# Opening stage of a six-layer decoder: bank waits moved to the engine that empties the bank, and the head-sum chain of each batch one step earlier

## The chip, the cores and the metric

One core of a Trainium2 chip runs the whole program. The metric is device time of one execution in microseconds (us), the median over runs. The engines are named as in the profile: PE (TensorE: matmuls and transposes), DVE (VectorE), ACT (ScalarE), POOL (GpSimd), and SP, which issues the DMAs. Each works through its own queue in order and waits on semaphores for the others.

## The reference

Two decoder layers with a layer norm behind each sublayer, on x of shape 8 x 256 x 512 (8 batches of 256 rows). Only the first two sublayers lie in the stretch that is changed:

```python
x = _layernorm(x + _L0_attn_ref(x, L0_attn_Wqkv, L0_attn_bqkv, L0_attn_Wout, L0_attn_bout), axis=-1)
x = _layernorm(x + _L0_xattn_ref(x, ctx_1024, mask_BxS2_bf1, L0_xattn_Wq, L0_xattn_Wk, L0_xattn_Wv, L0_xattn_Wo), axis=-1)
# then L0_ffn, L1_attn, L1_xattn, L1_ffn, each x = _layernorm(x + f(x))

# inside _L0_attn_ref
qkv = jnp.einsum('bsm,mhd->bshd', x, Wqkv) + bqkv
ob = jnp.einsum('...hqk,...hvd->...hqd', w, vb)
y = jnp.einsum('bshd,hdm->bsm', attn, Wout) + bout
# inside _L0_xattn_ref: 16 query heads of 128, 8 key/value heads, softmax over 256 context rows
attn = jax.nn.softmax(jnp.where(mask, scores, -jnp.inf), axis=-1)
```

In the first sublayer q, k and v are laid out (batch, row, head, dimension), so the attention runs over the 16 heads of each row, in one block. The last einsum sums `w` and `vb` over different indices: a softmax row sums to 1, and what is left is the sum of the values over the heads, the same for each head. So the sublayer is x times the value weights summed over heads (`wv_sum`), times the output weights summed over heads (`wo_sum`), plus biases. This is the head-sum chain. The second sublayer is a full cross attention.

## The kernel before

`opening_stage` computes the first two sublayers for all batches. The cross attention is cut in 32 units (4 quarters of the heads times 8 batches, `UNITS`), each with 4 heads (`PER`), 128 heads in all (`HEADS`). The schedule is written by hand as steps `FIRST` to `LAST`, -9 to 140: every engine loops over the same steps and does, in each, its share of several heads at different stages. In step i PE issues the queries of heads i and i+1 (even i only), the scores of head i-1, then the uses of the bank pair `a_ps` listed in `uses[i]`, then the outputs of head i-4 and, in odd steps, the projections of heads i-7 and i-6.

`a_ps` holds two banks, and the uses take them in turn: use n writes bank n % 2 and must wait until use n-2 has been emptied (`a_bank`). The kinds of use, and who empties them:

- `p` (transposed softmax of a head), `k`, `v` (keys and values of a unit): ACT copies the high part (`high`, counted in `a_hi`), DVE then subtracts it from the bank for the low part (`low`, counted in `a_out`).
- `x0`, `x` (transposes of a batch's rows before and after the first norm, two each) and `v0` (first values): ACT alone copies them. DVE waits for ACT's copy and counts `a_out` without work of its own.
- `y0` (two outputs of the head-sum chain) and `sum`: DVE alone.

All waits for a free bank are on `a_out`, which DVE counts in the order of uses.

The head-sum chain of batch b is `x0` (step 4b-9), `v0` (4b-8), `y0` (4b-7). POOL's `add_bias(b)` adds the bias to x once `x0` is transposed; DVE adds `y0` to x, takes row statistics (`normalise` part 0), POOL refines the inverse root (`finish_root`), and DVE scales the rows (`normalise` part 2, line 101). The scaled rows are transposed as `x` in step 4b-3, ACT makes the high part of xT and DVE subtracts for the low part in step 4b-2 (L814), and unit b begins its queries in step 4b. On DVE each step runs in this order:

```python
minima of head i-1 (L755)            # waits for the scores
low part of the queries (L760)       # even steps
normalise p of head i-2 (L765, L768)
for use in uses[i]: low(use)         # L699, L709
low part of o (L777)                 # odd steps, waits for ACT
add y_ps to x (L786)                 # steps 4n+2
normalise(b, part)                   # first norm: steps 4b-7, 4b-6, 4b-5
masks; low part of xT (L814); low parts of weights (L818)
```

On POOL each step runs `add_bias`, `finish_root`, `split_context` (high and low part of a unit's context). Lines of use: L442 transposes `x0` and `x`, L452 `v0`, L458 `y0`, L469 `k`, L481 `v`, L491 `p`, L508 queries, L525 scores, L540 outputs, L558 projections.

Of the kernel before, what the change touches and what calls it, by code (L numbers as in the profile page):

```python
# [17 lines left out]
QT = S // P  # L18
# [186 lines left out]
def opening_stage(core, wv, wo, bv, bo, x_in, xwq, xwk, xwv, xwo, ctx_T, mask_rows, kept, landing, load_ahead):  # L205
# [8 lines left out]
    PASSES = ((0, 0), (0, 1), (1, 0))  # L214
    PR = 3
    PARTS = 10
    FIRST, LAST = -9, HEADS + 12
    with ExitStack() as ctx:
        m = Room(nc, ctx, "s1")
        bias = m.sb("bias", [P, B, S])  # L220
# [58 lines left out]
            uses[PER * u].append(("v", u, 0))  # L279
        for b in range(B):  # L280
            for q in range(QT):
                uses[PER * b - 9].append(("x0", b, q))
                uses[PER * b - 7].append(("y0", b, q))
                uses[PER * b - 3].append(("x", b, q))
            uses[PER * b - 8].append(("v0", b, 0))
        uses[FIRST].append(("sum", 0, 0))
        order = [use for i in steps for use in uses[i]]
        a_at = {use: n for n, use in enumerate(order)}
        hi_at = {use: n for n, use in enumerate(u for u in order if u[0] in ("p", "k", "v", "x0", "v0", "x"))}

        parts = {i: [] for i in steps}
        for g in range(QUARTERS):
# [19 lines left out]
        @block.sync  # L312
        def _(sp):
            def context(u):
                if u:

                    sp.wait_ge(c_lo, u)
                sp.dma_start(c_in[:, :, :], ctx_T[:, :, u % B * S:(u % B + 1) * S]).then_inc(c_full, 16)

            def heads_in(g, of):  # L320
                if of == "kv":
                    sp.dma_start(raw("k", CK), xwk[:, :, 256 * g:256 * (g + 1)]).then_inc(raw_kv, 16)
                    sp.dma_start(raw("v", CK), xwv[:, :, 256 * g:256 * (g + 1)]).then_inc(raw_kv, 16)
                elif of == "q":
                    sp.dma_start(raw("q", DK), xwq[:, :, 512 * g:512 * (g + 1)]).then_inc(raw_q, 16)
                else:
                    sp.dma_start(raw("o", PER), xwo[:, PER * g:PER * (g + 1), :]).then_inc(raw_o, 16)

            sp.dma_start(core.x[:, 0:QT, :], x_in[:, 0:QT, :]).then_inc(x_first, 16)
            sp.dma_start(wo_sb, wo).then_inc(wo_full, 16)  # L330
            sp.dma_start(core.x[:, 8:12, :], wv).then_inc(s0_full, 16)
            sp.dma_start(bv_sb[...], bv).then_inc(s0_full, 16)
            sp.dma_start(bo_sb[...], bo).then_inc(s0_full, 16)
            context(0)
            heads_in(0, "kv")
            heads_in(0, "q")
            sp.dma_start(core.x[:, QT:2 * QT, :], x_in[:, QT:2 * QT, :]).then_inc(x_second, 16)
            sp.dma_start(seen[:, :, :], mask_rows.unsqueeze(0).broadcast_to([P, B, S])).then_inc(seen_full, 16)
            sp.dma_start(core.x[:, 2 * QT:4 * QT, :], x_in[:, 2 * QT:4 * QT, :]).then_inc(x_third, 16)
            heads_in(0, "o")  # L340

            sp.wait_ge(summed, 3)
            sp.wait_ge(a_full, a_at["sum", 0, 0] + 1)
            sp.dma_start(core.x[:, 4 * QT:, :], x_in[:, 4 * QT:, :]).then_inc(x_rest, 16)
            context(1)
            for u in range(UNITS):
                g = u // B
                if u < B:

                    sp.wait_ge(a_out, a_at["x", u, QT - 1] + 1)  # L350
                    sp.dma_start(kept[u], x_raw[:, :, :].rearrange("p k s -> p (k s)")).then_inc(x_kept, 16)
                if u + 2 < UNITS:
                    context(u + 2)
                if u % B == 2 and g + 1 < QUARTERS:

                    sp.wait_ge(w_lo, (g + 1) * PARTS)
                    for of in ("kv", "q", "o"):
                        heads_in(g + 1, of)
                if B <= u + 1 < UNITS:

                    sp.wait_ge(x_lo, u + 1)
                    if u + 1 == B:
                        sp.wait_ge(x_kept, B * 16)
                    sp.dma_start(x_raw[:, :, :].rearrange("p k s -> p (k s)"), kept[(u + 1) % B]).then_inc(x_back, 16)
                if u == UNITS - B + 2:

                    sp.wait_ge(w_lo, QUARTERS * PARTS)
                    load_ahead(sp)

        @block.gpsimd  # L370
        def _(pool):
            for tile, value in ((core.ident, 0.0), (core.identb, 0.0), (core.ones, 1.0), (bv_sum, 0.0)):
                pool.memset(tile[...], value).then_inc(zeroed, 1)
            pool.wait_ge(zeroed, 4)
            for t in (core.ident, core.identb):
                pool.affine_select(out=t[:, :], in_=t[:, :], compare_op=ALU.not_equal, fill=1.0,
                                   base=0, pattern=[[-1, P]], channel_multiplier=1).then_inc(consts, 1)

            def add_bias(b):
                if b == 0:  # L380
                    pool.wait_ge(s0_full, 3 * 16)

                pool.wait_ge(a_full, a_at["x0", b, QT - 1] + 1)
                xb = core.x[:, b * QT:(b + 1) * QT, :]
                pool.tensor_tensor(xb, xb, bo_sb[:, :].unsqueeze(1).broadcast_to([P, QT, D]), ALU.add).then_inc(bo_in, 1)

            def split_context(u):
                pool.wait_ge(c_full, (u + 1) * 16)
                if u >= 2:

                    pool.wait_ge(a_full, a_at["v", u - 2, 0] + 1)
                high, low = cT[:, u % 2, 0, :, :], cT[:, u % 2, 1, :, :]
                pool.tensor_copy(high, c_in[:, :, :]).then_inc(c_hi, 1)
                pool.wait_ge(c_hi, u + 1)
                pool.tensor_tensor(low, c_in[:, :, :], high.bitcast(F32), ALU.subtract).then_inc(c_lo, 1)

            root = Steps(pool, root_steps, ROOT_STEPS)

            def finish_root(b):

                pool.wait_ge(first_steps, b * FIRST_STEPS + FIRST_STEPS - 1)
                root.round(b)
                root_refine(root, pool, w["var"][:, :], w["rstd"][:, :], w["nt"][:, :])
                root.end()

            for i in steps:
                for use in uses[i]:
                    if use[0] == "x0" and use[2] == QT - 1:
                        add_bias(use[1])
                for b in range(B):  # L410
                    if i == PER * b - 6:
                        finish_root(b)
                if (i + 3) % PER == 0 and 0 <= (i + 3) // PER < UNITS:
                    split_context((i + 3) // PER)

        @block.tensor
        def _(pe):
            def a_bank(use):
                n = a_at[use]
                if n >= 2:  # L420

                    pe.wait_ge(a_out, n - 1)
                return a_ps[:, n % 2, :]

            def summed_rows(use):
# [18 lines left out]

            def first_values(use, b):

                pe.wait_ge(a_out, a_at["x0", b, QT - 1] + 1)
                if b == 0:
                    pe.wait_ge(summed, 3)
                t = a_bank(use)  # L450
# [3 lines left out]

            def first_output(use, b, q):

                pe.wait_ge(a_out, a_at["v0", b, 0] + 1)
                pe.matmul(a_bank(use), vT[:, q * P:(q + 1) * P], wo_sum[:, :], start=True, stop=True).then_inc(a_full, 1)  # L458

            def keys(use, u):  # L460
# [51 lines left out]
            def scores(h):  # L512
                u = h // PER
                if h % PER == 0:

                    pe.wait_ge(a_out, a_at["k", u, 0] + 1)
                if h % 2 == 0:

                    pe.wait_ge(q_out, h // 2 + 1)
# [9 lines left out]
            def outputs(h):  # L529
                u, j = h // PER, h % PER // 2  # L530

                pe.wait_ge(a_out, a_at["p", h, 0] + 1)
                if h % PER == 0:
                    pe.wait_ge(a_out, a_at["v", u, 0] + 1)
                if h % 2 == 0 and h:

                    pe.wait_ge(o_out, h // 2)
# [141 lines left out]
        def _(dve):  # L679
# [3 lines left out]
            def low(use):  # L683
# [13 lines left out]
                    of, to = t.rearrange("p (k n) -> p k n", k=QT), v[:, n % 2, :, :, :]  # L697
                if kind in ("p", "k", "v"):
                    dve.tensor_tensor(to[:, 1], of, to[:, 0].bitcast(F32), ALU.subtract).then_inc(a_out, 1)  # L699
                elif kind in ("x0", "x", "v0"):  # L700

                    if at:
                        dve.wait_ge(a_out, at)
                    dve.sem_inc(a_out, 1)
                elif kind == "y0":
                    if q == 0:
                        dve.wait_ge(bo_in, n + 1)
# [38 lines left out]
            for i in steps:  # L746
# [22 lines left out]
                                               some[:, h // PER % B:h // PER % B + 1], ALU.mult, ALU.mult)  # L769
                    ts.then_inc(p_full, 1)  # L770
                for use in uses[i]:
                    low(use)
                if i % 2 and 4 <= i < HEADS + 4:
                    pair = (i - 4) // 2
                    two = slice(2 * pair % 4, 2 * pair % 4 + 2)
# [4 lines left out]
                if i >= 10 and u < UNITS:  # L780
# [6 lines left out]
                    if u >= UNITS - B and part_of < LN_PARTS:  # L787
                        if part_of == 0:
                            dve.wait_ge(y_out, (u + 1) * QT)
                        normalise(b, part_of, B + b)  # L790
                for b in range(B):
                    if i == PER * b - 7:
                        dve.wait_ge(a_out, a_at["y0", b, QT - 1] + 1)
                        normalise(b, 0, b)
                    if i == PER * b - 6:
                        normalise(b, 1, b)
                    if i == PER * b - 5:
                        normalise(b, 2, b)
                        dve.sem_inc(x_norm, 1)
                if 0 <= i + 3 < B:  # L800
# [1697 lines left out]
```

## Time and profile before

| what | value |
|---|---|
| median of 3 runs | 2926.22 us (2924.99 to 2927.89) |
| the profiled execution, its time | 2924.51 us |
| its span | 2922.7 us |
| PE busy | 2475.3 us (85%) |
| DVE busy | 1802.4 us (62%) |
| ACT busy | 1264.8 us (43%) |
| POOL busy | 297.9 us (10%) |
| mean granted clock of PE | 0.948 |

The span is what the trace covers, from the first to the last instruction; the time of the same execution is 1.8 us longer. Busy time is the time in which an engine has an instruction running. The granted clock is given as a share of full speed, 2.4 GHz.

### The profile page before, as it was taken

What the parts mean: (1) busy time and instruction counts of PE and PEld (TensorE: products, weight loads), DVE (VectorE), ACT (ScalarE), POOL (GpSimd) and SP (SyncE); (2) the same over time, 40 slices, a digit from 0 to 9 for tenths busy, and PEclk for the clock granted to TensorE, in tenths of its full rate; (3) what the DMA queues carried; (4) which work ended last, traced back from release to release, by engine and by line L of the source; (5) the groups of instructions that cost most, each with busy time, mean ns of one, the idle gap of its engine ahead of it and who ended that gap; (6) DMA issues with size and microseconds to landing.
All of it is one profiled execution on the core that took longest, in us unless ns stands there. A gap on an engine that the chain in (4) does not pass through costs nothing. (4 is left out here: it accounts for less than half of the span.)

```text
span 2922.7 us, 46388 instructions
## 1 busy us (share of the span) xinstructions
PE 2475.3 (85%) x15730; PEld 1911.1 (65%) x15746; DVE 1802.4 (62%) x5199; ACT 1264.8 (43%) x2994; POOL 297.9 (10%) x535
## 2 busy tenths in 40 slices
PE   5889999999983999799999999995888888874664
PEld 3668999999863999476677766763655555541332
DVE  5656767667775566445445544454666666657886
ACT  2334545444433222244444444452544444436563
POOL 3211001000000000000000000002111111102220
PEclk8999999999996999999999999997999999996887
DMA  4101211212005000000000000001000000003001
GB/s 155 59 24 36 77 33 37 69 39 75 30 1 217 0 0 0 2 1 0 0 1 0 0 1 0 0 1 51 5 4 4 4 4 4 4 1 133 0 0 58
DMA packets 41151, 82.45 MB, mean 28 GB/s; under 512 B 4528, under 2 KB 17840, under 8 KB 39856
## 3 DMA queue, kind: packets, MB, share of 16 engines
q1 hardware_dynamic: 41008, 80.70, 7.8%
q8 instruction: 70, 1.15, 0.2%
q14 instruction: 73, 0.60, 0.1%
HBM read 72.30 MB, written 8.39 MB: 28 GB/s over the span
## 5 line engine op out<-in xcount | busy, mean ns | idle before, releaser
L1990 DVE TENSOR_REDUCE s_nmax<-s_a_ps 128x2 f32<-128x512 f32 x256 | 174.2, 686 | 195.1 <-PE s_a_ps L1772 188.1
L647 ACT ACTIVATE s_p<-s_ms,s_nmax 128x256 f32<-128x256 f32 x256 | 128.5, 503 | 194.4 <-DVE s_nmax L755 194.4
L755 DVE CUSTOM_DVE_ANT_0 s_ms<-s_s_ps,s_bias 128x256 f32<-128x256 f32 x256 | 98.1, 421 | 179.5 <-PE s_s_ps L525 179.0
L1375 ACT ACTIVATE l_wo_w<-l_wo_w,s_nmax 128x128 f32<-128x128 f32 (+1 forms) x256 | 114.4, 447 | 199.2 <-DVE s_nmax L1471 198.4
L508 PE MATMUL s_q_ps<-s_xT,s_wh 128*128 128x256 f32 x1024 | 189.9, 286 | 0.0
L1215 PE MATMUL s_s_ps<-l_wqb_w,s_lT 128*128 128x512 f32 x384 | 175.9, 597 | 16.5 <-DVE l_wo_w L1441 15.8
L914 PE MATMUL s_h_ps<-s_xh,s_t 128*128 128x256 f32 x704 | 173.3, 285 | 9.4 <-DVE s_xl L1002 9.4
L1886 ACT ACTIVATE s_pT<-s_s_ps 128x512 f32<-128x512 f32 x256 | 151.6, 606 | 59.7 <-PE s_s_ps L1785 57.6
L558 PE MATMUL s_y_ps<-s_wh,s_oT 128*128 128x512 f32 x512 | 175.6, 404 | 0.0
L914 PE MATMUL s_h_ps<-s_xl,s_t 128*128 128x256 f32 x704 | 172.7, 284 | 0.0
L508 PEld LDWEIGHTS s_q_ps<-s_xT,s_wh 128*128 128x128 f32 x1024 | 165.7, 194 | 6.0 <-issue 0.5
L1772 PE MATMUL s_a_ps<-s_kTz,s_qTx 128*128 128x256 f32 x512 | 137.2, 351 | 33.3 <-DVE s_nmax L1990 31.8
L1471 DVE CUSTOM_DVE_ANT_0 l_wo_w<-s_s_ps,s_bias 128x128 f32<-128x128 f32 (+1 forms) x256 | 80.9, 354 | 115.8 <-PE s_s_ps L1256 113.5
L508 PE MATMUL s_q_ps<-s_xT,s_wl 128*128 128x256 f32 x512 | 145.9, 285 | 0.0
L914 PEld LDWEIGHTS s_h_ps<-s_xh,s_t 128*128 128x128 f32 x704 | 135.2, 192 | 14.9 <-issue 11.2
L1772 PEld LDWEIGHTS s_a_ps<-s_kTz,s_qTx 128*128 128x128 f32 x512 | 83.7, 193 | 88.9 <-issue 44.8
L914 PEld LDWEIGHTS s_h_ps<-s_xl,s_t 128*128 128x128 f32 x704 | 135.2, 192 | 2.5
L642 ACT CAST s_qT<-s_q_ps 128x512 fp32r<-128x512 f32 x64 | 37.7, 589 | 213.0 <-PE s_q_ps L508 213.0
L1215 PEld LDWEIGHTS s_s_ps<-l_wqb_w,s_lT 128*128 128x128 f32 x384 | 71.0, 190 | 90.0 <-issue 65.1
L1456 DVE COPY l_wo_w<-s_s_ps 128x128 f32<-128x128 f32 x64 | 18.7, 292 | 179.1 <-PE s_s_ps L1215 175.5
L525 PE MATMUL s_s_ps<-s_kT,s_qT 128*128 128x256 f32 x768 | 117.2, 289 | 14.0 <-DVE s_qT L760 13.4
L965 ACT ACTIVATE s_u<-s_h_ps,s_scale 128x256 f32<-128x256 f32 x88 | 41.9, 477 | 200.1 <-PE s_h_ps L914 197.7
(304 smaller groups left out, 6713.2 us busy)
## 6 DMA issues: line engine op xcount, KB each, us to landing
s_x_raw<-kept SPq DMA_DIRECT2D x24, 512.0 KB, 3.3
s_c_in<-in_ctx_T SPq DMA_DIRECT2D x32, 256.0 KB, 2.8
l_wqb_w<-in_l_xwq SPq DMA_DIRECT2D x4, 1024.0 KB, 7.5
l_wqb_w<-in_l_xwo SPq DMA_DIRECT2D x4, 1024.0 KB, 10.0
kept<-s_x_raw SPq DMA_DIRECT2D x8, 512.0 KB, 2.7
l_wo_w<-in_l_wo SPq DMA_DIRECT2D x1, 4096.0 KB, 14.8
s_raw<-in_l_w1T SPq DMA_DIRECT2D x2, 2048.0 KB, 10.1
s_raw<-in_l_w2T SPq DMA_DIRECT2D x2, 2048.0 KB, 21.8
```

Of the source, the lines that this page charges most:

```text
L508: mm = pe.matmul(q_ps[:, j % 2 * S:(j % 2 + 1) * S], weight(of, "q", k, slice(j * HD, (j + 1) * HD)), xT[:, u % 2, by, k, :], start=(k == ...
L525: mm = pe.matmul(s_ps[:, h % 2, q * S:(q + 1) * S], qT[:, of, h % 4, q * P:(q + 1) * P], kT[:, u % 2, by, h % PER // 2, :], start=(n == 0) ...
L558: mm = pe.matmul(y_ps[:, q, :], oT[:, of, h % 4, q * P:(q + 1) * P], weight(by, "o", j, slice(0, D)), start=(j == 0 and n == 0), stop=(j = ...
L647: act.activation(p[:, h % PR, q, :], ms[:, h % 2, q, :], ACT.Exp, scale=-1.0, bias=nmax[:, h % PR, q:q + 1], accum_out=den[:, h % PR, q:q ...
L755: dve.tensor_tensor_reduce(ms[:, h % 2, q, :], s_ps[:, h % 2, q * S:(q + 1) * S], bias[:, h // PER % B, :], -SCALE, 3.0e38, ALU.add, ALU.m ...
L914: mm = pe.matmul(h_ps[:, f % 2, n * S:(n + 1) * S], t[:, k, f * P:(f + 1) * P], xp[:, k, :], start=(k == 0 and xp is xh), stop=(k == DK - ...
L1215: mm = pe.matmul(t, lT[:, k, q * P:(q + 1) * P], wqb_sb[:, k, chunk * 512:(chunk + 1) * 512], start=(k == 0), stop=(k == QL - 1))
L1375: act.activation(p[:, h % PR, q, 0:(q + 1) * P], ms[:, h % 2, q, 0:(q + 1) * P], ACT.Exp, scale=-1.0, bias=nmax[:, h % PR, q:q + 1], accum ...
L1471: last = dve.tensor_tensor_reduce(ms[:, h % 2, q, 0:n], s_ps[:, at[1], q * S:q * S + n], bias[:, S - n:S], -SCALE, 3.0e38, ALU.add, ALU.mi ...
L1772: mm = pe.matmul(a_ps[:, n % 2, q * S:(q + 1) * S], qTx[:, g % 2, pair, q * P:(q + 1) * P], kTz[:, GH * g + 2 * pair + e, :], start=True, ...
L1886: act.activation(pT[:, j % GH, :, :], s_ps[:, j % 2, :].rearrange("p (k n) -> p k n", k=QT), ACT.Exp).then_inc(s_out, 1)
L1990: dve.tensor_reduce(nmax[:, g % 2, :, 2 * pair + e], a_ps[:, n % 2, :].rearrange("p (q k) -> p q k", q=QT), AX_X, ALU.max, negate=True).th ...
```

## The change

First, the chain. `x0`, `v0`, `y0` of each batch come one step earlier (4b-10, 4b-9, 4b-8), with `finish_root` (4b-7) and the three parts of `normalise` (4b-8, 4b-7, 4b-6). `x`, `k`, `v`, `p`, `split_context`, the masks, the weights' parts and all else keep their steps. The stage has one more step at its start. The order of uses within steps of a unit is now: step 4n+2 `p`, `x0`, `x0`; 4n+3 `p`, `k`, `v0`; 4n `p`, `v`, `y0`, `y0`; 4n+1 `p`, `x`, `x`. Before: 4n+2 `p`; 4n+3 `p`, `k`, `x0`, `x0`; 4n `p`, `v`, `v0`; 4n+1 `p`, `x`, `x`, `y0`, `y0`.

Second, the waits. Uses that ACT alone empties are waited for on `a_hi`, the others on `a_out`, counted by a new index `out_at`. DVE no longer takes part in `x0`, `v0` and `x`.

```diff
-    FIRST, LAST = -9, HEADS + 12
+    FIRST, LAST = -10, HEADS + 12
...
-                uses[PER * b - 9].append(("x0", b, q))
-                uses[PER * b - 7].append(("y0", b, q))
+                uses[PER * b - 10].append(("x0", b, q))
+                uses[PER * b - 8].append(("y0", b, q))
                 uses[PER * b - 3].append(("x", b, q))
-            uses[PER * b - 8].append(("v0", b, 0))
+            uses[PER * b - 9].append(("v0", b, 0))
...
+        out_at = {use: n for n, use in enumerate(u for u in order if u[0] not in ("x0", "v0", "x"))}
...
-                    sp.wait_ge(a_out, a_at["x", u, QT - 1] + 1)
+                    sp.wait_ge(a_hi, hi_at["x", u, QT - 1] + 1)
...
-                    if i == PER * b - 6:
+                    if i == PER * b - 7:
                         finish_root(b)
...
-                    pe.wait_ge(a_out, n - 1)
+                    before = order[n - 2]
+                    if before in out_at:
+                        pe.wait_ge(a_out, out_at[before] + 1)
+                    else:
+                        pe.wait_ge(a_hi, hi_at[before] + 1)
...
-                pe.wait_ge(a_out, a_at["x0", b, QT - 1] + 1)
+                pe.wait_ge(a_hi, hi_at["x0", b, QT - 1] + 1)
...
-                pe.wait_ge(a_out, a_at["v0", b, 0] + 1)
+                pe.wait_ge(a_hi, hi_at["v0", b, 0] + 1)
...
-                elif kind in ("x0", "x", "v0"):
-
-                    if at:
-                        dve.wait_ge(a_out, at)
-                    dve.sem_inc(a_out, 1)
...
                 for use in uses[i]:
-                    low(use)
+                    if use in out_at:
+                        low(use)
...
                 for b in range(B):
+                    if i == PER * b - 8:
+                        dve.wait_ge(a_out, out_at["y0", b, QT - 1] + 1)
+                        normalise(b, 0, b)
                     if i == PER * b - 7:
-                        dve.wait_ge(a_out, a_at["y0", b, QT - 1] + 1)
-                        normalise(b, 0, b)
+                        normalise(b, 1, b)
                     if i == PER * b - 6:
-                        normalise(b, 1, b)
-                    if i == PER * b - 5:
                         normalise(b, 2, b)
                         dve.sem_inc(x_norm, 1)
```

The waits in `scores` and `outputs` for `k`, `p` and `v` change their count only (`out_at` in place of `a_at`).

## Rows read from the trace of the kernel before

**Rows 1.** The page's first line.

```profile
span 2922.7 us, 46388 instructions
```

**Rows 2.** Windows by pair of steps: length, busy us (instructions) by engine, PE clock, DMA.

```profile
46.16:91.88 45.72, 33.81 (x213) 29.44 (x212) 34.13 (x78) 17.91 (x43) 12.00 (x18) 0.85 0.09 33
91.88:108.95 17.07, 14.19 (x90) 12.48 (x89) 11.39 (x30) 7.49 (x17) 6.99 (x15) 0.90 0.03 9
...
162.58:180.56 17.98, 14.19 (x90) 12.45 (x89) 10.50 (x28) 6.90 (x16) 6.80 (x15) 0.91 0.01 1
180.56:199.89 19.33, 16.12 (x102) 12.66 (x100) 8.93 (x23) 6.33 (x16) 0.00 (x0) 0.91 0.12 42
199.89:216.32 16.43, 12.63 (x89) 11.24 (x88) 10.47 (x28) 6.91 (x16) 5.46 (x14) 1.00 0.00 1
216.32:234.22 17.90, 14.69 (x101) 12.06 (x100) 9.15 (x24) 6.32 (x16) 1.35 (x1) 1.00 0.12 44
234.22:246.50 12.28, 11.56 (x82) 10.38 (x81) 8.46 (x25) 5.56 (x14) 4.21 (x14) 1.00 0.07 23
```

**Rows 3.** Timeline of PE: start, duration, engine, line, operation, idle before and releaser.

```profile
211.75 1.23 PE L442 MATMUL s_a_ps<-ident,x 128*128 128x128 f32 x8 [3.33 <-DVE s_pT L699]
212.73 0.96 PE L540 MATMUL s_o_ps<-s_pT,s_v 128*128 128x256 f32 x6
...
223.09 0.64 PE L452 MATMUL s_a_ps<-s_x0T,s_wv_sum 128*32 128x256 f32 x8 [1.15 <-DVE s_pT L699]
...
228.30 0.63 PE L442 MATMUL s_a_ps<-ident,x 128*128 128x128 f32 x4 [2.06 <-DVEq L704]
228.76 2.11 PE L458 MATMUL s_a_ps<-s_wo_sum,s_vT 128*128 128x512 f32 x4
230.31 1.27 PE L540 MATMUL s_o_ps<-s_pT,s_v 128*128 128x256 f32 x6
```

**Rows 4.** Timeline of DVE over the same two pairs.

```profile
205.93 0.68 DVE L699 TENSOR_TENSOR s_pT<-s_a_ps,s_pT 128x512 fp32r<-128x512 f32 x1
...
207.72 1.21 DVE L814 TENSOR_TENSOR s_xT<-s_x_raw,s_xT 128x1024 fp32r<-128x1024 f32 x1
208.85 0.42 DVE L755 CUSTOM_DVE_ANT_0 s_ms<-s_s_ps,s_bias 128x256 f32<-128x256 f32 x1
...
210.91 0.69 DVE L699 TENSOR_TENSOR s_pT<-s_a_ps,s_pT 128x512 fp32r<-128x512 f32 x1 [0.43 <-ACT s_pT L599]
...
225.40 0.42 DVE L755 CUSTOM_DVE_ANT_0 s_ms<-s_s_ps,s_bias 128x256 f32<-128x256 f32 x1 [1.86 <-PE s_s_ps L525]
...
230.91 0.69 DVE L709 TENSOR_TENSOR x<-s_a_ps,x 128x512 f32<-128x512 f32 x1 [0.40 <-PE s_a_ps L458]
...
232.85 1.28 DVE L85 BATCH_NORM_STATS2 s_bn<-x 128x6 f32<-128x512 f32 x2
...
234.76 0.17 DVE L62 TENSOR_SCALAR s_rstd<-s_var 128x2 int32<-128x2 int32 x1
```

**Rows 5.** Timeline of POOL over the first of the two pairs.

```profile
213.12 2.39 POOL L385 TENSOR_TENSOR x<-x,s_bo 128x1024 f32<-128x1024 f32 x1 [9.22 <-PE s_a_ps L442]
```

**Rows 6.** Scaling of rows: its durations (min/median/max ns); timelines of DVE and POOL.

```profile
L101 DVE TENSOR_SCALAR x<-x,s_mv,s_rstd x32: 533/546/2667, 26.7 to 874.7; 128x512 f32<-128x512 f32 x32
...
74.30 2.76 DVE L101 TENSOR_SCALAR x<-x,s_mv,s_rstd 128x512 f32<-128x512 f32 x2 [2.29 <-DVEq L704]
...
73.64 2.38 POOL L385 TENSOR_TENSOR x<-x,s_bo 128x1024 f32<-128x1024 f32 x1 [7.69 <-PE s_a_ps L442]
```

**Rows 7.** Timelines of PE and DVE in the prologue.

```profile
45.42 1.09 PE L442 MATMUL s_a_ps<-ident,x 128*128 128x128 f32 x4 [7.50 <-DVEq L704]
...
34.26 0.69 DVE L709 TENSOR_TENSOR x<-s_a_ps,x 128x512 f32<-128x512 f32 x1 [1.89 <-PE s_a_ps L458]
...
47.31 2.75 DVE L101 TENSOR_SCALAR x<-x,s_mv,s_rstd 128x512 f32<-128x512 f32 x2 [2.04 <-DVEq L704]
...
58.25 0.69 DVE L709 TENSOR_TENSOR x<-s_a_ps,x 128x512 f32<-128x512 f32 x1 [2.62 <-PE s_a_ps L458]
```

More of the change, by code:

```diff
@@ L514, in scores @@
                 if h % PER == 0:
-                    pe.wait_ge(a_out, a_at["k", u, 0] + 1)
+                    pe.wait_ge(a_out, out_at["k", u, 0] + 1)
                 if h % 2 == 0:
@@ L530, in outputs @@
                 u, j = h // PER, h % PER // 2
-                pe.wait_ge(a_out, a_at["p", h, 0] + 1)
+                pe.wait_ge(a_out, out_at["p", h, 0] + 1)
                 if h % PER == 0:
-                    pe.wait_ge(a_out, a_at["v", u, 0] + 1)
+                    pe.wait_ge(a_out, out_at["v", u, 0] + 1)
                 if h % 2 == 0 and h:
```

## The prediction

> **What bounds the kernel now.** I read the page first: TensorE (PE) holds most of the span [rows 1], so the question is where PE stands idle in the stretch that the edit touches. All edited waits and moved steps belong to batches whose head-sum chain runs in steps -9 to 21 and whose second transposes run up to step 25; after that the program of each step is the same. So I cut the start of the trace at the first query matmul of each pair of steps (pairs because queries are issued in even steps) and read busy time by pair [rows 2]. The reader should see three things. A pair with batch work has 3 to 4 us more length than PE work, the pair from 234.22 us, without a chain, only 0.7. Even pairs with `x0` (steps 4n+2, 4n+3) last 16.43 us, odd pairs with `v0`, `y0`, `x` 17.90, at full granted clock. And half of the eight pairs from 91.88 to 234.22 us were at 0.90 or 0.91 and 1.4 to 1.5 us longer.
>
> Then the timeline of one unit of four heads, 199.89 to 234.22 us. PE stalls 3.33 us ahead of `x0`, 1.15 ahead of `v0`, 2.06 ahead of the second `x` transpose [rows 3]. All three are the same wait: the two banks of `a_ps` rotate, the use two places back is the transposed softmax `p` of the same step, and its bank is freed by the subtraction on VectorE (DVE). DVE comes to it only after the step's row minima, query subtraction and normalisation of p, and those stand behind what the step before left in DVE's queue. From the step's first minima to the release on PE it is 2.90 us both times: 208.85 to 211.75 and 225.40 to 228.30 [rows 3, 4]. So here DVE's queue sets the end, through `low("p")`.
>
> **Part 1: the waits.** `x0`, `v0` and `x` have no DVE work; before, DVE waits for ScalarE's copy and only then counts `a_out`. Now PE and SP wait on `a_hi`. In the unit read, the banks freed this way are not those that PE stalls for: the stalls end with `low("p")`, which stays on `a_out`. DVE, for its part, is waiting for the next PE result anyway when ScalarE's copy is done. I cost this part at nothing in steps 6 to 25. Its cover is that wait for `p`; without it the hand-over would save at most the gap between two such engines, a few tenths per use. It can pay only in the prologue, part 4.
>
> **Part 2: `x0` and `norm 2` into the even step.** New order on PE in step 4n+2: `p`, `x0`, `x0`; in 4n+3: `p`, `k`, `v0`. Second `x0` now has `p` two places back, and so has `v0`. By the rows of the unit: `low("p")` of the even step starts at 205.93; the bank comes free 0.84 us after such a start (210.91 to 211.75), so the second `x0` starts at 206.77. Its four transposes last 0.63 [rows 3], POOL's `add_bias` follows 0.14 later (211.75 + 1.23 to 213.12) at 207.54 and holds until 209.93 [rows 5]. On DVE, after the y additions, stands now `normalise(b, 2)`, two `x<-x` operations, at 207.72, where the xT subtraction was [rows 4]. It runs into `add_bias`. Uncontended one lasts 0.546, the longest 2.667 [rows 6]. The case at 74.30 us shows what happens: the pair took 2.76 us and ended at 77.06, 1.04 after POOL's `add_bias` ended at 76.02 [rows 6]; today, once projections run, the two stand behind the subtraction of o, whose wait outlasts most of `add_bias`. Put in here it ends at 209.93 + 1.04 = 210.97; the xT subtraction (1.13, from 207.72 to 208.85) ends at 212.10; the minima of step 4n+3 begin there instead of at 208.85. Plus 2.90, `v0` starts at 215.00, lasts 0.6, and the outputs and projections behind it 3.59 (212.73 to 216.32): the pair ends at 219.19, 2.87 later. Four even pairs (steps 6 to 19; in the first there are no y additions, but `add_bias` and ScalarE's later xT cast then hold the xT subtraction, and I price it the same): 11.5 us. The queues moved past: SP gets nothing new, its transfer to `kept` follows the `x` transposes of the unchanged step; POOL's root is a step earlier and `split_context` now stands behind it, needed a pair later. If the two engines miss each other, `normalise` costs 1.09: xT ends at 209.94, `v0` at 212.84, pair at 217.03, +0.71 each, 2.8 for four. By the starts, POOL is 0.18 ahead, so I take 2.87.
>
> The Trainium skill (SBUF — State Buffer, section "SBUF: two separate sides") calls the port pair of DVE and GpSimd an exclusive lock: who starts first holds it for the whole instruction and the other fully blocks. The trace agrees at 74.30 us (POOL began at 73.64). By it alone a start of DVE first would give the smaller price of this part, 2.8 us in the four pairs, and a start of POOL first the larger, 11.5.
>
> **Part 3: `y0` and `norm 0` into step 4n.** New order in step 4n: `p`, `v`, `y0`, `y0`; in 4n+1: `p`, `x`, `x`. From 216.32: the first `y0` starts where `v0` did, 223.09. The second DVE addition starts 2.15 after the first `y0` matmul (228.76 to 230.91), so at 225.24, and lasts 0.69; the statistics and start of the root 2.08 (232.85 to 234.76 + 0.17) [rows 4]. These stood at the end of step 4n+1, in time in which DVE was waiting for the next queries; that cover is gone, for they are now ahead of the minima of 4n+1. These start at 228.01 instead of 225.40; plus 2.90, the second `x` starts at 230.91; 0.46 to the end of `x` (228.30 to 228.76), 3.91 from the outputs to the next queries (230.31 to 234.22): 235.28, 1.06 later. `y0` itself is moved, not added, and its 1.55 us has left the tail. Four odd pairs (steps 8 to 21): 4.2 us.
>
> **Part 4: the prologue, up to step 5.** Here is the gain. `y0` of batch 1 goes ahead of `x` of batch 0 and needs no DVE hand-over, so it is done while DVE waits for the first root; DVE loses its wait of 1.89 us for it. `x0` of batch 2 leaves the place behind `k` (PE idle 7.50, DVE 2.04), and `y0` of batch 2 is issued before step 1 (DVE idle 2.62) [rows 7]. Together 6.55 us of DVE idle. Against it: in this stretch DVE has masks, weight remainders, statistics and minima one after another, so PE's gaps move rather than close; the scaling of batch 1 and 2 still meets POOL (2.75 now, [rows 7]), with `split_context(0)` behind the second root; the statistics of batch 2 stand ahead of the first minima, 2.08 + 2×0.69; and steps 4, 5 pay part 3's 1.06. Laying these in order I come within 1 us of today at step 4 and at step 6. Taken: 0. Ends: -6.55 (all idle recovered), and +3.3, two more collisions at 2.76 - 1.09.
>
> **Part 5: the clock.** Of the eight pairs four ran partly at the lower of PE's two levels, 1.2 GHz (granted mean 0.90 to 0.91), costing 19.33 - 17.90 = 1.43 and 17.98 - 16.43 = 1.55 [rows 2]; the same kinds of stalls stand in the pairs at 1.00, so not every stall brings it on. Stalls get longer (4 us where 3.33 and 2.06 were, and a new one of 2.5 ahead of the second `x0`), so more pairs can fall: none to four, 0 to 6 us. I take two, 3.0.
>
> **Sum.** 11.5 + 4.2 + 0 + 0 + 3.0 = 18.7 us over the profiled execution's 2924.5 (its span 2922.7 [rows 1] and 1.8 around it): 2943.2. The median of the three runs is 1.7 above that execution, so 2944.9. The bounds: 2.8 + 4.2 - 6.55 = +0.5, 2927; 15.7 + 3.3 + 6 = +25, 2951.
>
> **The rivals.**
> The forecast, DVE's two moved pieces delay `low("p")` and one of them meets `add_bias`: 2945, chance 0.50.
> DVE and POOL miss each other (y additions a little shorter, or `add_bias` later): 2.8 + 4.2 + 3 = +10, 2936. For it: only 0.18 us lies between the starts. Against it: at 77.06, as said, and a miss by DVE being first leaves its second operation to be caught. 0.22.
> The prologue wins, on the other side. PE stalls 7.50 ahead of the second `x0` of batch 2, and in 46.16 to 91.88 it is idle 45.72 - 33.81 = 11.9 [rows 2, 7]; if DVE's masks and weights are not the limit there, 19.4 us could go, and 15.7 come back later: 2922. It decides from the point where step 4's queries start more than 15.7 us earlier than now. Against it: DVE is busy 34.13 of the same 45.72. 0.10.
> The edit does nothing that can be measured: DVE idle in the prologue recovered and engines missing each other, +0.5 to +5: 2927 to 2931. 0.13.
> Worse than the range, with longer stalls bringing the clock down in every pair: above 2952, 0.05.
>
> A measurement of this kernel can tell about 0.2%, 5.9 us, from no change. So faster 0.10, same 0.14, slower 0.76. The range 2927 to 2951 reaches from the bound of the washout to the bound of the forecast; outside stay the faster case and the worst. The forecast's own is 2937 to 2951.
>
> **What the next profile would show.** Right: even pairs 19.2 us and odd pairs 19.0 at full clock; a PE stall of about 4 us ahead of `v0` released by `low("p")`, one of about 4 ahead of the second `x`, one of 2.5 ahead of the second `x0`; `normalise`'s scaling near 3.2 us, ending 1.0 after `add_bias`; step 6's queries near 91.9 us; everything from step 26 on the same length, shifted. Wrong, if the stalls in front of `v0` are no longer than 2.5, or if the time of step 6's queries is far below 91.9, or if a stall ends with something other than `low("p")`.

## The result and the profile after

The changed kernel takes 2942.23 us (2940.44 to 2947.46, four runs), the kernel before 2926.91 beside it: 1.0062 times as long, 95% interval 1.0049 to 1.0074. The forecast was 2945, its range 2927 to 2951. The profiled execution took 2940.44 us against 2924.51, 15.9 more.

The same cut as in [rows 2], at the first query of each pair of steps from step 0 on (windows; columns as there). First the changed kernel:

```profile
0.00:43.62 43.62, 21.01 (x84) 11.97 (x84) 24.42 (x37) 11.84 (x20) 16.84 (x39) 0.84 0.67 241
43.62:52.26 8.64, 8.00 (x55) 6.65 (x55) 5.93 (x11) 1.17 (x2) 0.00 (x0) 1.00 0.00 1
52.26:70.52 18.26, 10.34 (x71) 8.68 (x68) 15.65 (x43) 8.61 (x22) 7.31 (x15) 0.87 0.13 44
70.52:89.88 19.36, 13.01 (x85) 11.67 (x81) 11.61 (x33) 6.77 (x17) 4.89 (x14) 0.85 0.00 1
89.88:109.19 19.31, 14.11 (x97) 12.77 (x97) 9.83 (x23) 7.87 (x18) 2.40 (x1) 0.92 0.11 42
109.19:129.27 20.08, 15.45 (x93) 13.38 (x92) 9.61 (x27) 5.86 (x15) 4.28 (x14) 0.92 0.10 28
129.27:149.75 20.48, 15.80 (x97) 13.99 (x96) 11.46 (x24) 7.27 (x17) 2.38 (x1) 0.83 0.42 141
149.75:169.78 20.03, 15.39 (x93) 13.28 (x92) 9.61 (x27) 5.86 (x15) 4.29 (x14) 0.91 0.09 31
...
210.35:230.88 20.53, 14.26 (x98) 12.61 (x96) 11.49 (x24) 7.28 (x17) 2.41 (x1) 0.92 0.03 10
230.88:250.92 20.04, 15.40 (x94) 13.10 (x92) 9.62 (x27) 5.86 (x15) 4.29 (x14) 0.91 0.09 31
250.92:262.70 11.78, 11.41 (x81) 10.37 (x80) 7.62 (x21) 4.40 (x12) 1.91 (x2) 1.00 0.11 38
```

Step 6 begins at 89.88 us; before it began at 91.88 [rows 2]. The two that are left out (steps 14 to 17) repeat 20.53 and 20.04. Even pairs, 16.4 to 18.0 before, now last 19.3 to 20.5; odd pairs, 17.9 to 19.3, now 20.0. PE's busy time over the whole run hardly changes (2475.3 us before, 2476.2 now), the granted clock is below 1.00 in all eight, and the first pair without a chain is 0.5 shorter (12.28 before). By step 26 the changed kernel is 16.2 us behind (278.25 against 262.04), which is the whole of the difference.

Timelines of steps 18 to 21 of the changed kernel, PE, DVE, POOL. L446 is `x0` and `x`, L456 `v0`, L462 `y0`, L703 `low`, L101 the row scaling, L814 the xT subtraction, L754 the minima, L386 the bias addition.

```profile
217.10 0.63 PE L446 MATMUL s_a_ps<-ident,x 128*128 128x128 f32 x4 [2.13 <-DVE s_pT L703]
...
225.15 0.64 PE L456 MATMUL s_a_ps<-s_x0T,s_wv_sum 128*32 128x256 f32 x8 [4.14 <-DVE s_pT L703]
...
237.64 1.96 PE L462 MATMUL s_a_ps<-s_wo_sum,s_vT 128*128 128x512 f32 x4 [1.15 <-DVE s_pT L703]
239.03 1.27 PE L544 MATMUL s_o_ps<-s_pT,s_v 128*128 128x256 f32 x6
...
245.40 0.63 PE L446 MATMUL s_a_ps<-ident,x 128*128 128x128 f32 x4 [3.49 <-DVE s_pT L703]
```

```profile
218.07 2.89 DVE L101 TENSOR_SCALAR x<-x,s_mv,s_rstd 128x512 f32<-128x512 f32 x2
221.12 1.23 DVE L814 TENSOR_TENSOR s_xT<-s_x_raw,s_xT 128x1024 fp32r<-128x1024 f32 x1 [0.16 <-DVE x L101]
222.26 0.42 DVE L754 CUSTOM_DVE_ANT_0 s_ms<-s_s_ps,s_bias 128x256 f32<-128x256 f32 x1
...
240.36 1.29 DVE L85 BATCH_NORM_STATS2 s_bn<-x 128x6 f32<-128x512 f32 x2
...
242.29 0.17 DVE L62 TENSOR_SCALAR s_rstd<-s_var 128x2 int32<-128x2 int32 x1
242.50 0.42 DVE L754 CUSTOM_DVE_ANT_0 s_ms<-s_s_ps,s_bias 128x256 f32<-128x256 f32 x1
```

```profile
217.81 2.41 POOL L386 TENSOR_TENSOR x<-x,s_bo 128x1024 f32<-128x1024 f32 x1 [10.49 <-PE s_a_ps L446]
```

The chain of causes stands in these rows. The bias addition starts at 217.81, 0.26 before the scaling, which ends at 220.96, 2.89 after its start, where in steps 6 and 7, with the addition beginning only at its end, it lasts 1.00; the xT subtraction and the minima follow, and `v0` waits 4.14 us. In the odd pair the statistics end and the minima start in the same place, 242.50, and the second `x` waits 3.49. All four stalls end with `low("p")`. From the pair's start `v0` is at 14.80 (forecast 15.11), the second `x` at 14.52 (14.59).

### The profile page after: what moved, and what is told of

It reads as the page before. It is cut to its first block and busy times, and to the rows that moved or that the text cites. A ratio compares the mean times of both kernels' runs of the same rounds, so it can differ in the third digit from the quotient of the medians.

```text
span 2938.7 us, 46345 instructions
## 1 busy us (share of the span) xinstructions
PE 2476.2 (84%) x15730; PEld 1915.6 (65%) x15746; DVE 1806.3 (61%) x5199; ACT 1265.4 (43%) x2994; POOL 296.9 (10%) x535
## 3 DMA queue, kind: packets, MB, share of 16 engines
q8 instruction: 70, 1.15, 0.2%
## 5 line engine op out<-in xcount | busy, mean ns | idle before, releaser
L754 DVE CUSTOM_DVE_ANT_0 s_ms<-s_s_ps,s_bias 128x256 f32<-128x256 f32 x256 | 98.1, 421 | 195.1 <-PE s_s_ps L529 194.6
L1456 DVE COPY l_wo_w<-s_s_ps 128x128 f32<-128x128 f32 x64 | 18.7, 292 | 177.0 <-PE s_s_ps L1215 175.5
```

The costliest lines, as they stand in the source:

```text
L754: dve.tensor_tensor_reduce(ms[:, h % 2, q, :], s_ps[:, h % 2, q * S:(q + 1) * S], bias[:, h // PER % B, :], -SCALE, 3.0e38, ALU.add, ALU.m ...
```

## The experiments

The cuts quoted below are the same pairs of steps. Theory 1 is the prediction's: the loss is what DVE's queue holds ahead of the step's minima. Theory 2: it is PE's new order, one more use behind `p`, whatever DVE holds. Theory 3: the new waits cost.

**waits_only**: the changed kernel with the chain put back.

```diff
-                uses[PER * b - 10].append(("x0", b, q))
-                uses[PER * b - 8].append(("y0", b, q))
+                uses[PER * b - 9].append(("x0", b, q))
+                uses[PER * b - 7].append(("y0", b, q))
...
-            uses[PER * b - 9].append(("v0", b, 0))
+            uses[PER * b - 8].append(("v0", b, 0))
```

(and `FIRST`, `finish_root`, `normalise` one step later, as before)

> The new waits alone, the chain at its old steps. Theory 1 (the loss comes from what DVE's queue holds ahead of the step's minima: the first statistics in odd pairs, the scaling and POOL's bias addition in even pairs): the waits are neutral in units, and let v0 of batch 1 start about 0.9 us earlier in the prologue: 2925 to 2927 us. Theory 2 (the loss comes from PE's order: one more use of the bank pair stands behind p in a step, whatever DVE holds): also 2925 to 2927. Theory 3 (the new waits themselves cost): 2932 or more.

Measured: 2916.49 us against 2924.6, ratio 0.9977, interval 0.9967 to 0.9986. No theory expected this. Step 6 begins at 88.28, 3.6 us earlier than before. The reason is the start of the stage. The timeline of PE and DVE there:

```profile
8.11 5.72 PE L435 MATMUL s_a_ps<-x,s_same 128*128 128x512 f32 x8 [1.62 <-DMA x<-in_l_wo]
...
11.66 3.67 DVE L742 TENSOR_REDUCE s_wv_sum<-x 128x128 f32<-128x2048 f32 x1 [9.20 <-DMA s_bo<-in_l_bo]
...
20.87 0.64 PE L456 MATMUL s_a_ps<-s_x0T,s_wv_sum 128*32 128x256 f32 x8 [0.67 <-ACT s_x0T L625]
```

And the kernel before:

```profile
11.62 5.64 PE L431 MATMUL s_a_ps<-x,s_same 128*128 128x512 f32 x8 [5.15 <-DVEq L704]
...
23.63 0.64 PE L452 MATMUL s_a_ps<-s_x0T,s_wv_sum 128*32 128x256 f32 x8 [1.63 <-DVEq L704]
```

And ACT and DVE in the kernel before:

```profile
5.66 0.58 ACT L621 COPY s_x0T<-s_a_ps 128x512 f32<-128x512 f32 x1 [3.64 <-PE s_a_ps L442]
...
11.44 3.67 DVE L743 TENSOR_REDUCE s_wv_sum<-x 128x128 f32<-128x2048 f32 x1 [8.99 <-DMA s_bo<-in_l_bo]
```

The `sum` matmuls need the bank of the first `x0`. ACT had emptied it by 6.24 us, but DVE counted it only behind its own wait for weights and biases (its first reduction starts at 11.44 there). With the wait on ACT they start at 8.11 instead of 11.62, and behind them `y0` of batch 0 1.8 us earlier (18.51 to 16.71). `v0` of batch 1 gains 2.8. The rest is clock: two pairs from 0.90 and 0.91 to 1.00, worth 1.5 each by the filled kernels below, and the pair of steps 24 and 25, 15.54 to 14.00. That the new waits brought these three pairs up is likely, as the gain stands in the median of ten runs, but no run shows by which way. Each unit's odd pair is 0.1 shorter, as costed: next to nothing.

```profile
88.28:103.80 15.52, 12.65 (x91) 11.25 (x89) 11.44 (x30) 7.49 (x17) 5.65 (x14) 1.00 0.00 1
103.80:121.59 17.79, 14.58 (x101) 12.05 (x100) 9.15 (x24) 6.33 (x16) 1.35 (x1) 1.00 0.55 193
```

**chain_only**: the kernel before with the chain one step early, `a_out` still counted by DVE for all uses.

> The kernel before with the chain one step early, and the old waits: DVE still waits for ScalarE's copies and counts them. Theory 1: in step 4n+2 DVE waits for the second x0 copy (218.36 in the changed kernel's trace) ahead of the y additions, 1.5 us later than it began them; the bias addition holds the scaling until 220.2 anyway, so most of that is covered. 2942 to 2946, and the 2 us gained in the prologue mostly gone. Theory 3 (the new waits cost): clearly under 2942.

Measured: 2950.96 us, one run, beside 2924.97. Step 6 begins at 99.18: in the prologue the early chain costs 7.3 us with the old waits, where with the new ones it began at 89.88. From step 10 on its pairs (20.52, 20.00, 20.49 and so on) are those of the changed kernel within 0.04, so the old waits are covered in the units, as expected. The size was missed by 5 us. At step 26 it is 10.5 behind the changed kernel: 9.3 by step 6, 2.8 more in the first pair (22.13 against 19.31), 1.6 back in the second (18.50 at full clock against 20.08). Theory 3 is out.

**norm2_back**, **norm0_back**, **norms_back**: the changed kernel with the scaling, the statistics, or both in their old steps.

```diff
-                    if i == PER * b - 8:
+                    if i == PER * b - 7:      # norm0_back, norms_back
                         dve.wait_ge(a_out, out_at["y0", b, QT - 1] + 1)
                         normalise(b, 0, b)
...
-                    if i == PER * b - 6:
+                    if i == PER * b - 5:      # norm2_back, norms_back
                         normalise(b, 2, b)
                         dve.sem_inc(x_norm, 1)
```

> The changed kernel with the row scaling (normalise part 2) back in step 4b-5. Theory 1: in even pairs the scaling, 2.89 us in the changed kernel's trace plus a gap of 0.16, leaves the place ahead of the xT subtraction, so the minima of step 4n+3 and v0 come 3.0 us earlier; four pairs: 12 us off 2942, so 2930. Odd pairs stay at 20.0. Theory 2: no change, 2942, the stall ahead of v0 stays at 4.1.

> The changed kernel with the row statistics (normalise part 0) back in step 4b-7. Theory 1: the minima of step 4n+1 start right behind the second y0 addition, 2.14 us earlier (240.36 instead of 242.50 in the changed kernel's trace), in five odd pairs: 10 us off 2942, so 2932; even pairs stay at 20.5. Theory 2: no change, 2942.

> Both back: the chain of matmuls one step early, statistics and scaling in their old steps. Theory 1: 12 and 10 us off 2942: 2920, so 7 below the kernel before; even pairs near 17.5, odd near 18. Theory 2: 2942.

Measured: 2934.35 us (ratio to before 1.0045, 1.0028 to 1.0062), 2929.56 (1.0020, 1.0010 to 1.0030) and 2927.07 (1.0010, 1.0000 to 1.0020). With PE's order untouched 7.9, 12.7 and 15.2 us go (good to some 2 us, as the kernel before itself differs by 2.3 between the two sets of runs). So Theory 2 is out as the whole cause, and Theory 1 doesn't cover the whole loss either, as the comparison with waits_only below shows. With norm0_back odd pairs at full clock last 17.04 to 17.06, and the second `x` waits 2.06 again. Its total was missed by 2.4 us (2932 expected), and its even pairs didn't stay as they were either: they last 20.8 to 21.3, the first 21.72, at 0.84 and 0.78 of the clock. With norm2_back even pairs are 17.93 at 0.90 of the clock, but only three of the four: the first, steps 6 and 7, stays at 19.27. The timeline of DVE in that pair, norm2_back:

```profile
99.45 1.96 DVE L812 TENSOR_TENSOR s_xT<-s_x_raw,s_xT 128x1024 fp32r<-128x1024 f32 x1 [2.38 <-ACT s_xT L641]
```

And POOL's there:

```profile
97.93 2.40 POOL L386 TENSOR_TENSOR x<-x,s_bo 128x1024 f32<-128x1024 f32 x1 [9.64 <-PE s_a_ps L446]
```

Without y additions the xT subtraction waits 2.38 for ACT's cast, which the early `x0` has pushed back, and is then held by the bias addition: 1.96 instead of 1.23. The scaling was not what set this pair. That pair, and a last odd pair of 21.23 at 0.84 of the clock, are where its 2930 was missed by 4 us. norms_back missed its 2920 by 7 for the same reason, now in every unit; and five of its eight pairs ran at 0.84 or 0.91 of the clock. Its pair of steps 10 and 11, and the rows of PE, ACT and DVE in it:

```profile
124.78:142.84 18.06, 12.75 (x98) 11.39 (x97) 10.33 (x24) 7.28 (x17) 6.33 (x14) 1.00 0.57 190
```

```profile
131.64 0.63 PE L446 MATMUL s_a_ps<-ident,x 128*128 128x128 f32 x4 [2.23 <-DVE s_pT L703]
138.65 0.64 PE L456 MATMUL s_a_ps<-s_x0T,s_wv_sum 128*32 128x256 f32 x8 [3.08 <-DVE s_pT L703]
...
132.30 0.59 ACT L625 COPY s_x0T<-s_a_ps 128x512 f32<-128x512 f32 x1 [1.12 <-PE s_a_ps L446]
132.79 1.05 ACT L641 CAST s_xT<-s_x_raw 128x1024 fp32r<-128x1024 f32 x1
...
133.88 1.96 DVE L812 TENSOR_TENSOR s_xT<-s_x_raw,s_xT 128x1024 fp32r<-128x1024 f32 x1 [1.19 <-ACT s_xT L641]
```

Against waits_only, which has the same waits and DVE's scaling and statistics in the same steps, norms_back is still 10.6 us slower (2927.07 against 2916.49, one set of runs). What differs is that `x0`, `v0`, `y0` come a step earlier, with ACT's copies, DVE's addition of `y0`, the bias addition and the root. The rows show the way in an even pair. The second `x0` waits 2.23 for the bank of `p`; ACT copies it ahead of its cast of xT; DVE waits 1.19 for the cast, and the bias addition holds the subtraction; so `v0` waits 3.08 where it waited 1.15, and at full clock the pair lasts 18.06 against 16.42. An odd pair is 0.73 shorter (17.07 against 17.80). So of the 25.7 us that lie between waits_only and the changed kernel some 15 go when DVE's two pieces go back, and some 10 stay with the earlier order. In the changed kernel the even pairs from step 10 on hide this second path: at steps 18 and 19 the cast ended at 219.30 and the scaling at 220.96. 7.9 of the 10.6 us are there by step 26; the rest falls behind it, where the program is the same, and isn't explained.

**bias_after_norm**: POOL's bias addition is kept off the scaling.

```diff
+                if b:
+                    pool.wait_ge(x_norm, b)
                 pool.wait_ge(a_full, a_at["x0", b, QT - 1] + 1)
```

> The changed kernel with POOL's bias addition of batch b also waiting until the scaling of batch b-1 is done, so that the two can't collide. If only the scaling is held by POOL's addition: it lasts 1.1 instead of 2.9 us and four even pairs get 1.8 shorter: 2935. If the xT subtraction behind it, with two inputs in SBUF, is held as well: the addition runs from about 219.3 to 221.7 and the xT subtraction ends near 222.8, where it ended at 222.26: 2942 to 2944, and the xT subtraction shows over 3 us instead of 1.2.

Measured: 2943.41 us, one run. The timeline of DVE in the pair of steps 18 and 19, which lasts 20.84 (20.53 in the changed kernel):

```profile
221.58 1.00 DVE L101 TENSOR_SCALAR x<-x,s_mv,s_rstd 128x512 f32<-128x512 f32 x2
222.84 3.32 DVE L816 TENSOR_TENSOR s_xT<-s_x_raw,s_xT 128x1024 fp32r<-128x1024 f32 x1 [0.27 <-ACT s_xT L643]
```

And POOL's there:

```profile
222.71 2.37 POOL L388 TENSOR_TENSOR x<-x,s_bo 128x1024 f32<-128x1024 f32 x1 [11.92 <-DVEq L801]
```

The scaling lasts 1.00, and the xT subtraction 3.32. So 2.4 us of POOL's addition stand ahead of whichever of these two DVE operations meets it. The Trainium skill (SBUF — State Buffer, "SBUF: two separate sides") has an exclusive lock between GpSimd and DVE operations in a two-port mode, or with two inputs in SBUF if GpSimd's operation reads SBUF; the xT subtraction has two such inputs, POOL's addition reads x, and the trace agrees: it started 0.13 us behind the addition and ended 1.08 behind its end.

**keep_busy** and **keep_busy_before**: matmuls whose results nobody reads, written to `q_ps`, which the next queries overwrite. In the changed kernel 30 ahead of `v0` and 24 ahead of the second `x`; in the kernel before 24 ahead of `x0` and 14 ahead of the second `x`.

```diff
+                    if q == 1 and 3 <= b <= 6:
+                        keep_busy(24)
...
+            def keep_busy(n):
+
+                for _ in range(n):
+                    pe.matmul(q_ps[:, 0:S], weight(0, "q", 0, slice(0, HD)), weight(0, "q", 1, slice(0, S)),
+                              start=True, stop=True)
...
+                if b >= 4:
+                    keep_busy(30)
```

> The changed kernel with matmuls of no use (their results are overwritten) put into the stalls: 30 ahead of v0 of batches 4 to 7, 24 ahead of the second x of batches 3 to 6, 0.12 us each at full clock, less than the stalls of 4.1 and 3.5. If the lower clock of the eight pairs comes from the stalls: granted clock 1.00 in pairs where it was 0.91, 1.5 us off each even and 1.15 off each odd pair: 10 us off, 2932. If the clock has another cause: 2940 to 2943.

> The kernel before with matmuls of no use in its stalls: 24 ahead of x0 of batches 4 to 7, 14 ahead of the second x of batches 3 to 6. Three or four of its eight pairs ran at the lower clock, 1.5 us each: 2920 to 2922 if the stalls are the cause. With the changed kernel's 2926.2 under the same treatment the clock's share of the difference is what both lose: the difference left over, 5 us or more, is the mechanism at full clock. If the difference goes to nothing, the clock was the whole of it.

Measured: 2926.24 us and 2917.86, one run each. The pairs of steps 18 to 21, first the changed kernel with the fill, then the kernel before with it:

```profile
202.21:221.11 18.90, 16.35 (x127) 14.97 (x126) 11.48 (x24) 7.27 (x17) 2.39 (x1) 1.00 0.12 39
221.11:239.54 18.43, 16.75 (x117) 14.86 (x116) 9.61 (x27) 5.85 (x15) 4.30 (x14) 1.00 0.02 4
```

```profile
193.80:210.24 16.44, 15.59 (x114) 14.14 (x113) 10.47 (x28) 6.92 (x16) 5.49 (x14) 1.00 0.00 1
210.24:228.07 17.83, 16.37 (x115) 13.77 (x114) 9.16 (x24) 6.33 (x16) 1.35 (x1) 1.00 0.13 45
```

More matmuls, and 16 and 7.6 us less against the medians (14.2 and 6.7 between the profiled executions): more than the 10 expected in the changed kernel, and in the kernel before a time of 2917.86 where 2920 to 2922 were expected. Between the two filled kernels 8.4 us are left (at least 5 expected). The granted clock is 1.00 in all pairs of steps 8 to 23 (0.92 in the first pair of the changed one). So the stalls bring on the lower clock, 1.2 GHz for part of a pair, and here is the mechanism at full clock: +2.46 in an even pair, +0.60 in an odd one. Which pair falls stays open: in steps 10 to 13 of waits_only stalls of 3.33, 1.15 and 2.07 us stand in pairs at 1.00.

Step 26 begins at 265.32 and 255.92, 9.4 us apart. But steps 24 and 25 ran at full clock in the changed kernel with the fill and not in the kernel before with it:

```profile
251.32:265.32 14.00, 11.97 (x90) 11.12 (x88) 8.15 (x22) 7.10 (x18) 2.01 (x2) 1.00 0.13 44
```

```profile
240.37:255.92 15.55, 13.52 (x90) 12.47 (x88) 8.21 (x23) 5.94 (x16) 2.02 (x2) 0.89 0.16 52
```

Without that 1.55 the difference is 10.9. In the kernels without the fill this pair is the same, 15.54 and 15.55. So of the 16.2 us 10.9 are waiting and 5.3 are clock.

**late_before**, **late_after**, **late_norms_back**, **late_waits**: PE issues `x0`, `v0`, `y0` and `x` behind outputs and projections of the step; the order of uses of `a_ps` is unchanged.

```diff
                 for use in uses[i]:
...
-                    elif kind in ("x0", "x"):
-                        x_over(use, n, q)
...
                 if 4 <= i < HEADS + 4:
                     outputs(i - 4)
                 if i % 2 and 7 <= i < HEADS + 7:
                     project(i - 7)
                     project(i - 6)
+                for use in uses[i]:
+                    kind, n, q = use
+                    if kind in ("x0", "x"):
+                        x_over(use, n, q)
...
```

> The kernel before with PE's uses of the head-sum chain and the x transposes issued behind outputs and projections of their step, so that the wait for p's bank is covered by 0.8 us of outputs and, in odd steps, 2.8 of projections. Theory 1: the stalls of 3.33 and 2.06 go, of 1.15 some 0.35 stays: 6 us a unit in five units, and up to 6 of lower clock: 2890 to 2900. A rival: DVE and ScalarE wait longer for x0 and x and hand the delay to the next step's minima: 2915 or more.

> The changed kernel with PE's chain uses behind outputs and projections of their step. Theory 1 (the chain's shift costs only because PE stands waiting for p's bank): in odd steps 3.6 us of outputs and projections cover the stalls of 4.1 and 3.5, and no lower clock; the new stall ahead of the second x0 stays in part, 2.1 less 0.8 of outputs, in five units, with the 0.35 left ahead of y0: 1.5 us a unit above the same reordering of the kernel before (2892.9), less 2 from the prologue: 2896 to 2902. Rival (the shift costs beyond the stalls, DVE's queue being the limit): still 16 above, 2909.

> Chain of matmuls one step early, statistics and scaling in their old steps, PE's chain uses late. DVE's queue holds nothing more ahead of the minima than before, but the second x0 still waits behind p in the even step with only 0.8 us to cover it: 1.3 us a unit above late_waits: 2894 to 2900. If it is below 2888, the early chain is worth having once its stalls are covered.

> The new waits alone, the chain at its old steps, and PE's chain uses behind outputs and projections. The waits' 3.6 us in the prologue add to the reordering; what they gained by the clock in two pairs is gone there already: 2888 to 2890. If the reordering covers the same stalls as the waits: 2893.

| kernel | us | ratio to the kernel before | 95% interval |
|---|---|---|---|
| late_before | 2892.86 | 0.9892 | 0.9875 to 0.9908 |
| late_after | 2899.24 | 0.9909 | 0.9893 to 0.9926 |
| late_norms_back | 2899.92 | 0.9917 | 0.9900 to 0.9933 |
| late_waits | 2888.28 | 0.9876 | 0.9859 to 0.9892 |

All four are in their ranges. Two pairs of late_waits, steps 18 to 21, and the longest stalls that PE has left in them for a bank of `a_ps`:

```profile
171.74:184.99 13.25, 12.79 (x91) 11.20 (x89) 11.52 (x30) 5.47 (x14) 2.48 (x12) 1.00 0.08 33
184.99:200.14 15.15, 14.16 (x103) 12.05 (x101) 8.37 (x22) 7.58 (x19) 4.51 (x3) 1.00 0.07 24
```

```profile
192.06 0.64 PE L456 MATMUL s_a_ps<-s_x0T,s_wv_sum 128*32 128x256 f32 x8 [0.66 <-DVE s_pT L705]
...
198.75 1.95 PE L462 MATMUL s_a_ps<-s_wo_sum,s_vT 128*128 128x512 f32 x4 [0.33 <-ACT s_x_raw L633]
```

The waits at the old steps with late issue beat the kernel before by 1.2% and the changed kernel by more. Once PE has other work in the waiting time, the early chain costs 11 us over late_waits. Rows of PE in steps 18 and 19 of late_after, and in steps 22 and 23 of late_norms_back:

```profile
189.04 0.63 PE L446 MATMUL s_a_ps<-ident,x 128*128 128x128 f32 x4 [1.42 <-DVE s_pT L705]
...
197.09 0.64 PE L456 MATMUL s_a_ps<-s_x0T,s_wv_sum 128*32 128x256 f32 x8 [1.33 <-DVE s_pT L705]
```

```profile
215.45 0.50 PE L473 MATMUL s_a_ps<-s_cT,s_wh 128*128 128x256 f32 x2 [3.39 <-POOL s_cT L396]
```

late_after keeps stalls of 1.42 ahead of the second `x0` and 1.33 ahead of `v0`, and its pairs of steps 18 to 21 last 15.46 and 15.01, 2.1 us more than the 13.25 and 15.15 above in one unit. late_norms_back, with scaling and statistics in their old steps, is no faster (2899.92 against 2899.24). Its unit of steps 14 to 17 is 1.0 us shorter (15.34 and 14.10 against 15.47 and 15.00), but steps 22 and 23 last 17.07 against 14.70: there PE waits 3.39 us for POOL's `split_context`. So here too part of the cost comes with the earlier order of matmuls and stays when DVE's pieces go back.

## Why the prediction was right

The direction and the mechanism hold: in the units DVE's two moved pieces delay `low("p")`, and the scaling meets `add_bias`. The size (15.3 us between the medians, 15.9 between the profiled executions, 18.7 forecast) was hit in part by luck. The waits alone gave 8.1 us (waits_only) where nothing was forecast, and the chain cost 25.7 over them (26.0 over the kernel before in chain_only, one run) where 18.7 was forecast. The two misses nearly cancel. The terms can be set against the traces one by one.

- **Part 1, waits: nothing.** Right within units at full clock (0.1 in an odd pair). In the prologue it failed: I had put it down as covered, with its gain in part 4, and missed that DVE's count stood behind its wait for the first DMAs. waits_only: 3.6 us by step 6, and by clock 3.1 more in two pairs (17.07 to 15.52 and 19.33 to 17.79) and 1.5 in steps 24 and 25.
- **Part 2, even pairs: 2.87 each, 11.5.** At full clock 2.46 to 2.48 in three pairs (keep_busy pair), 0.4 less, 0.3 of it since the scaling ended 0.74 behind the bias addition, not 1.04. (The rows of the prediction give a pair of 19.30, not the 19.2 in its list of signs.) The first came to 4.13 there (19.76 against 15.63): some of it is clock (0.92), some the fill itself (its 30 matmuls ran from 101.26 to about 105.0, and the bank was free at 104.34), and the rest comes by ACT's late cast and the held xT subtraction, which I named but didn't price on its own. Sum 11.5, as forecast, from unequal parts. POOL was first, by 0.26 against the forecast 0.18, so the rival of the miss didn't come; bias_after_norm shows that it would have moved the hold rather than saved it, so that rival's price of 0.71 a pair was wrong. Missed was how close ACT's late cast stands behind the scaling: with the scaling back in its old step it holds every even pair (norms_back).
- **Part 3, odd pairs: 1.06 each, 4.2.** At full clock 0.60, so 2.4. The start of the second `x` was right (14.52 against 14.59). The tail was not: I took 3.91 us from outputs to the next queries, in which the outputs take 1.11 (230.31 to 231.42) behind `y0`; behind the second `x` they take 0.80 (235.95 to 236.75 in keep_busy). With `y0` gone from there the whole tail from the second `x` was 4.00 instead of 4.37 (235.54 to 239.54 in keep_busy).
- **Part 4, prologue: 0, between -6.55 and +3.3.** -2.0 by step 6. The parts were misread: new waits -3.6, the early chain then +1.6. The other-sided rival needed more than 15.7 there and had 2.0.
- **Part 5, clock: 3.0, up to 6.** 5.3, by the filled kernels at step 26. All eight pairs dropped, not six, and where pairs with and without the fill can be set side by side, each lost 1.6 (20.53 against 18.90, 20.04 against 18.43). The prediction has four pairs of the kernel before 1.4 to 1.5 us longer for the clock; of the first, steps 6 and 7, this can't be read from 17.07 against 16.43, as it has no y additions, but waits_only has it at full clock at 15.52. I also left out steps 24 and 25, which differ by 1.55 when the clock falls; it fell in both kernels and cancels.
- Not in the sum: the pair of steps 22 and 23 is 0.5 shorter. The last batch's statistics have left the end of step 21 ahead of it: with the scaling put back it stays at 11.78 (norm2_back), with the statistics back it is 12.32 (norm0_back).

So the sum was carried by offsetting errors: the waits' gain at nothing and the odd pairs' tail too dear on one side, the clock too cheap and the chain's cost in the prologue (7.3 with the old waits, 1.6 with the new) at nothing on the other.

## What to carry to other kernels

Moving a stage's work one step earlier in a written schedule also moves it ahead of other work in each engine's queue: what decides is not the engine's load but what then stands before the operation that frees a bank or starts the next hand-over. A semaphore should be counted by the engine that did the work; counted by a third one it inherits all of that engine's waits, here a DMA at the start. And a wait that can't be shortened is cheaper behind independent work in the same step: putting four kinds of matmul behind outputs and projections gave 32 us, where shifting the chain lost 16 with new waits that alone gain 8.

## What the runs showed of the hardware

- Filling PE's stalls with useless matmuls made the changed kernel 16 us faster than itself (2926.24, one run, against 2942.23) and brought the granted clock from 0.83 to 0.92 up to 1.00 in seven of eight pairs. Beside their own length the stalls of a pair of some 20 us (2.13 and 4.14, or 1.15 and 3.49) cost 1.6 us by the clock. Shorter ones (3.33; 1.15 and 2.07) left some pairs at 1.00 and others at 0.90 or 0.91, and no run shows what decides.
- A bias addition on POOL of 2.4 us held a DVE scaling (2.89 instead of 1.00) and, when moved, a DVE subtraction of two SBUF tensors (3.32 instead of 1.23). POOL, which had begun first, was not slowed (2.37 to 2.41). In the prologue of norms_back a DVE subtraction had begun first and ran to 63.52, and the addition lasted 3.35 (DVE, then POOL):

```profile
61.67 1.85 DVE L812 TENSOR_TENSOR s_xT<-s_x_raw,s_xT 128x1024 fp32r<-128x1024 f32 x1 [0.35 <-ACT s_xT L641]
...
62.40 3.35 POOL L386 TENSOR_TENSOR x<-x,s_bo 128x1024 f32<-128x1024 f32 x1
```
